# Layer-1 projections of a two-layer recurrent model as three float32r passes each, with x and the weights split ahead of time

**Trace summary.** How to read it: one execution, slowest core, us unless ns; L and a number is a source line. 1 busy time by engine, 2 the same in 40 slices (tenths; PEclk the granted TensorE clock), 3 DMA queues, 4 the chain that set the end, 5 groups by cost and what they waited for, 6 DMA issues and landing times. The chain is left out here.

```text
span 3276.8 us, 47767 instructions
## 1 busy us (share of the span) xinstructions
PE 2696.3 (82%) x16994; PEld 1748.3 (53%) x16994; DVE 1857.3 (57%) x5243; ACT 1684.0 (51%) x3718; POOL 727.2 (22%) x732
## 2 busy tenths in 40 slices
PE   5886799999994579999999999999999999983011
PEld 2443334433433446776777777777767776763010
DVE  2321777777761245555555555555555555554997
ACT  2443577777770055555555555555555555541110
POOL 3665021122112411111111111111111111101436
PEclk9988799999997789999999999999999999996555
DMA  2444433333314530000000000000000000001013
GB/s 80 155 134 130 128 116 107 108 109 110 107 50 153 180 110 3 3 3 10 3 11 3 4 9 4 3 11 3 11 3 4 9 3 4 3 4 62 26 40 114
DMA packets 127699, 174.34 MB, mean 53 GB/s; under 512 B 19312, under 2 KB 100592, under 8 KB 127344
## 3 DMA queue, kind: packets, MB, share of 16 engines
q1 hardware_dynamic: 119280, 162.43, 16.1%
q0 software_dynamic: 8192, 8.94, 1.0%
HBM read 115.21 MB, written 56.10 MB: 52 GB/s over the span
## 5 line engine op out<-in xcount | busy, mean ns | idle before, releaser
L732 DVE CUSTOM_DVE_ANT_0 a_masked<-ps,a_behind 128x128 bf16<-128x128 f32 (+3 forms) x1024 | 446.7, 487 | 138.8 <-PE ps L618 137.3
L704 ACT ACTIVATE a_p<-ps 128x1024 f32<-128x1024 f32 (+2 forms) x384 | 337.8, 881 | 150.3 <-PE ps L643 148.6
L1407 DVE TENSOR_TENSOR m_mem<-ps,m_mem 128x516 f32<-128x516 f32 x224 | 155.8, 695 | 392.8 <-PE ps L1153 392.8
L1038 POOL TENSOR_TENSOR m_pr<-m_pr,m_prec 128x512 f32<-128x512 f32 x128 | 133.0, 1039 | 988.0 <-DVE m_prec L1379 988.0
L1290 ACT ACTIVATE m_am<-ps,m_rd 64x128 f32<-64x128 f32 x896 | 251.5, 355 | 108.3 <-DVE m_rd L1396 106.0
L1153 PEld LDWEIGHTS ps<-m_delta,m_kn 128*128 128x128 f32 x1792 | 231.6, 193 | 139.1 <-issue 92.4
L618 PE MATMUL ps<-a_k,a_q 96*128 96x128 bf16 (+3 forms) x1024 | 233.1, 309 | 83.0 <-DVE a_rowmax L732 46.5
L1153 PE MATMUL ps<-m_delta,m_kn 128*128 128x129 f32 x1792 | 246.9, 280 | 24.8 <-DVE m_delta L1402 24.8
L1080 PE MATMUL ps<-m_xT,m_wk 128*128 128x512 f32 x512 | 262.2, 595 | 0.0
L1080 PE MATMUL ps<-m_xT,m_wq 128*128 128x512 f32 x512 | 243.2, 598 | 10.1 <-issue 8.8
L598 POOL DMA_DIRECT2D outs<-a_o x256 | 127.9, 506 | 547.9 <-ACT a_o L691 528.2
(11 more groups left out here) (238 smaller groups left out, 5053.0 us busy)
## 6 DMA issues: line engine op xcount, KB each, us to landing
parts<-p_part SPq DMA_DIRECT2D x192, 128.0 KB
a_q<-parts SPq DMA_DIRECT2D x64, 192.0 KB
a_k<-parts SPq DMA_DIRECT2D x64, 192.0 KB
values<-p_v SPq DMA_DIRECT2D x16, 544.0 KB, 4.7
a_v<-values SPq DMA_DIRECT2D x64, 136.0 KB
outs<-a_o POOLq DMA_DIRECT2D x256, 34.0 KB, 2.2
a_q<-parts SPq DMA_DIRECT2D x64, 128.0 KB
a_k<-parts SPq DMA_DIRECT2D x64, 128.0 KB
```

The source lines that it names most:

```text
L704: nc.scalar.activation(pt[u % 2][:, h0:h0 + n, START[k]:START[k + 1]], src, ACT.Exp, scale=float(HD) ** -0.5).then_inc(exp_done, 1)
L732: last = nc.vector.tensor_tensor_reduce(masked[:, to:to + wide], ps[:, 4 + at % 2, h * wide:(h + 1) * wide], behind[:, S - wide:S], 1.0, - ...
L1407: nc.vector.tensor_tensor(mem[:, :, :], region(0, WB), mem[:, :, :], ALU.add).then_inc(mem_ready, 1)
```

**Timings so far.**

| what | value |
|---|---|
| three executions | 3273.44, 3277.49, 3283.75 us; median 3277.49 |
| profiled execution | 3278.63 us, span 3276.8 us |
| TensorE (PE) busy | 2696.3 us, 82% of the span |
| VectorE (DVE) busy | 1857.3 us, 57% |
| ScalarE (ACT) busy | 1684.0 us, 51% |
| GpSimd (POOL) busy | 727.2 us, 22% |
| DMA | 174.34 MB, mean 53 GB/s |
| L1080, projections of q and k on PE | 243.2 + 262.2 us |
| L1059, projection of v on PE | 230.3 us |

**Computes.**

```python
x1 = x + attn0 * ffn0 * sigmoid(ffn0)        # layer 0, as the kernel gates it
xn = layernorm(x1)                           # no gain, no shift
q = (xn @ Wq).reshape(B, S, 16, 128)         # 256 -> 2048; k and v alike
k = (xn @ Wk).reshape(B, S, 16, 128)
v = (xn @ Wv).reshape(B, S, 16, 128)
for seg in range(8):                         # for each head, one after the other
    local = softmax(causal(qq @ kk.T / sqrt(128))) @ vv
    att   = (sigma_q @ mem) / (sigma_q @ z)
    out   = sigmoid(beta) * att + (1 - sigmoid(beta)) * local
    mem  += sigma_k.T @ (vv - (sigma_k @ mem) / (sigma_k @ z))
    z    += sigma_k.sum(axis=0)
s1 = concat(out) @ Wo
```

**Change tried.** float32r is a type of four bytes whose matmul goes through TensorE as one instruction. Each weight and x is split into hi (its value as float32r) and lo (the rest), and each product becomes three matmuls: hi x hi, hi x lo, lo x hi. The weights are split on GpSimd in the attention stage of layer 0 (24 pieces of 128 x 512, two instructions each) and stored to DRAM. x1 is normalised, turned, split and stored in the gate stage, which is unrolled and does ffn ahead of attn. The recurrence has the head groups outermost: it loads the split weights of a group once, and the split x of every window (1 MB, double buffered). The normalisation and the turning leave the recurrence. The layer-0 projection's semaphores are cleared and given back at its end.

```diff
@@ attend_layer0 @@
+            def split_raw(n):
+
+                r, at = raw[n % 2][:, :, :, :].rearrange("p i k n -> p i (k n)"), split[n % 2]
+                hi, lo = (at[:, :, a, :] if n < H else at[:, a, :, :] for a in range(2))
+                pool.wait_ge(raw_in, 32 * (n + 1))
+                if n >= 2:
+                    pool.wait_ge(w_stored[n % 2], 16 * (n // 2))
+                nc.gpsimd.tensor_copy(hi, r).then_inc(hi_ready, 1)
+                pool.wait_ge(hi_ready, n + 1)
+                nc.gpsimd.tensor_tensor(lo, r, hi, ALU.subtract).then_inc(lo_ready, 1)
+                pool.wait_ge(lo_ready, n + 1)
+                if n + 1 < N_SPLIT:
+                    load_raw(n + 1)
+                dst = wqk_dram[n] if n < H else wv_dram[(n - H) // KC, (n - H) % KC]
+                pool.dma_start(dst, at[:, :, :, :].rearrange("p i a n -> p (i a n)").bitcast(F32)).then_inc(w_stored[n % 2], 16)
+
...
+            load_raw(0)
             for u in range(NU):
+                if u < N_SPLIT:
+                    split_raw(u)
                 store(u)
...
@@ gate_layer0 @@
+            def store_turned(b):
+                sp.wait_ge(lo_ready, b + 1)
+                sp.dma_start(xt_dram[b], xT[b % PAR][:, :, :, :].rearrange("p a k n -> p (a k n)").bitcast(F32)).then_inc(xt_out[b % PAR], 16)
...
+            def turn_x(b):
+                pe.wait_ge(xn_ready, b + 1)
+                for c in range(KC):
+                    for k in range(NBLK):
+                        last = nc.tensor.transpose(turned(b)[:, c, k * P:(k + 1) * P], xn[:, k, c * P:(c + 1) * P], ident)
+                last.then_inc(xt_psum, 1)
...
+            def take_hi(b):
+                act.wait_ge(xt_psum, b + 1)
+                if b >= PAR:
+                    act.wait_ge(xt_out[b % PAR], 16 * (b // PAR))
+                nc.scalar.activation(xT[b % PAR][:, 0, :, :], turned(b), ACT.Copy).then_inc(hi_ready, 1)
...
+            def normalise(b):
+                dve.wait_ge(x1_ready, b + 1)
+                for k in range(NBLK):
+                    last = nc.vector.bn_stats(stats[:, k, :], x1[b % PAR][:, k, :])
+                last.then_inc(stat_ready, 1)
+                dve.wait_ge(stat_ready, b + 1)
+                for k in range(NBLK):
+                    last = nc.vector.bn_aggr(mv[:, k, :], stats[:, k, :])
+                last.then_inc(var_ready, 1)
+                dve.wait_ge(var_ready, b + 1)
+                dve.wait_ge(rstd_ready, b + 1)
+                if b:
+                    dve.wait_ge(xt_psum, b)
+                for k in range(NBLK):
+                    last = nc.vector.tensor_scalar(xn[:, k, :], x1[b % PAR][:, k, :], mv[:, k, 0:1], rstd[:, k:k + 1], ALU.subtract, ALU.mult)
+                last.then_inc(xn_ready, 1)
+
+            def take_lo(b):
+                dve.wait_ge(hi_ready, b + 1)
+                nc.vector.tensor_tensor(xT[b % PAR][:, 1, :, :], turned(b), xT[b % PAR][:, 0, :, :], ALU.subtract).then_inc(lo_ready, 1)
...
@@ recur_layer1 @@
-        wq, wk, wv = (t.sb("m_" + n, [P, KC, NGRP * GH * DK]) for n in ("wq", "wk", "wv"))
+        wqk = [t.sb(f"m_wqk{h}", [P, 2, 2, KC, DK], F32R) for h in range(GH)]
+        wv = t.sb("m_wv", [P, KC, 2, GH * DK], F32R)
...
-        xT = t.sb("m_xT", [P, KC, S])
+        xT = [t.sb(f"m_xT{n}", [P, 2, KC, S], F32R) for n in range(PAR)]
...
+                self.i, self.g, self.b, self.par = i, i // B, i % B, i % 2
...
-            for turn in range(B):
-                for n, m, o in windows(turn, turn == B - 1):
-                    window(n, m, o)
+            for i in range(NWIN):
+                window(Group(i), Group(i + 1) if i + 1 < NWIN else None, Group(i - 1) if i else None)
...
+            for i in range(NWIN):
+                m = Group(i)
+                if m.b == B - 1 and m.g + 1 < NGRP:
+                    sp.wait_ge(proj_ready, m.upto(2 * GH, 2))
+                    load_qk(m.g + 1, 0)
+                    sp.wait_ge(v_psum, m.upto(NBLK, NBLK))
+                    load_v(m.g + 1)
+                    for h in range(1, GH):
+                        sp.wait_ge(proj_ready, m.upto(2 * GH, 2 * h + 2))
+                        load_qk(m.g + 1, h)
+                if i + PAR < NWIN:
+                    sp.wait_ge(v_psum, m.upto(NBLK, NBLK))
+                    sp.wait_ge(proj_ready, m.upto(2 * GH, 2 * GH))
+                    load_x(i + PAR)
+                if i >= 2:
+                    store(Group(i - 2))
...
-            def turn_x(b, first=False):
-                pe.wait_ge(xn_ready, b + 1)
-                if not first:
-
-                    pe.wait_ge(qk_ready, (b * NGRP) * (2 * GH))
-                for c in range(KC):
-                    for k in range(NBLK):
-                        last = nc.tensor.transpose(ps[:, 2 + c, k * P:(k + 1) * P], xs[:, k, c * P:(c + 1) * P], ident)
-                last.then_inc(xt_psum, 1)
-
...
-                    pe.wait_ge(w_in, group_in(m.g))
-                    pe.wait_ge(xt_ready, m.b + 1)
+                    pe.wait_ge(x_in[m.par], 16 * (m.i // PAR + 1))
+                if bank == 2 and c == 0:
+                    pe.wait_ge(wqk_in[h], 16 * (m.g + 1))
                 if c == 0 and not (m.first and h == 0):
                     pe.wait_ge(qk_ready, m.upto(2 * GH, 2 * h + bank - 3))
-                weights = wq if bank == 2 else wk
-                last = nc.tensor.matmul(ps[:, bank, :], weights[:, c, m.head(h) * DK:(m.head(h) + 1) * DK], xT[:, c, :],
-                                        start=(c == 0), stop=(c == KC - 1))
+                hi, lo = (wqk[h][:, bank - 2, a, c, :] for a in range(2))
+                x_hi, x_lo = (xT[m.par][:, a, c, :] for a in range(2))
+                for n, (weights, x) in enumerate(((hi, x_hi), (hi, x_lo), (lo, x_hi))):
+                    last = nc.tensor.matmul(ps[:, bank, :], weights, x, start=(c == 0 and n == 0), stop=(c == KC - 1 and n == 2))
                 if c == KC - 1:
                     last.then_inc(proj_ready, 1)
 
             def project_v(m, k, bank):
-                product(ps[:, bank, :], [(xT[:, c, k * P:(k + 1) * P], wv[:, c, m.g * GH * DK:(m.g + 1) * GH * DK])
-                                         for c in range(KC)]).then_inc(v_psum, 1)
+                if k == 0:
+                    pe.wait_ge(wv_in, 16 * (m.g + 1))
+                blk = slice(k * P, (k + 1) * P)
+                product(ps[:, bank, :], [(xT[m.par][:, a, c, blk], wv[:, c, i, :])
+                                         for c in range(KC) for a, i in ((0, 0), (0, 1), (1, 0))]).then_inc(v_psum, 1)
```

More of the change, by code:

```diff
@@ L10 @@
 BF16 = mybir.dt.bfloat16
+F32R = mybir.dt.float32r
 ALU = mybir.AluOpType
@@ L550, in attend_layer0 @@
         ot = [t.sb(f"a_o{n}", [P, S]) for n in range(NOUT)]
+        raw = [t.sb(f"a_raw{n}", [P, 2, KC, DK]) for n in range(2)]
+        split = [t.sb(f"a_split{n}", [P, 2, 2, KC * DK], F32R) for n in range(2)]
+        raw_in, hi_ready, lo_ready = t.sem("a_raw_in"), t.sem("a_hi_ready"), t.sem("a_lo_ready")
+        w_stored = [t.sem(f"a_w_stored{n}") for n in range(2)]
         rowmax = t.sb("a_rowmax", [P, NBLK * GH])
@@ L599, in store, with load_raw @@
                                    ot[u % NOUT][h * QUAD:h * QUAD + HD + 1, :]).then_inc(o_stored[u % NOUT], 16)
+            def load_raw(n):
+                r = raw[n % 2]
+                if n < H:
+                    cols = slice(n * DK, (n + 1) * DK)
+                    for i, src in enumerate((A["Wq"], A["Wk"])):
+                        pool.dma_start(r[:, i, :, :], src[:, cols].rearrange("(k p) n -> p k n", p=P)).then_inc(raw_in, 16)
+                else:
+                    g, k = (n - H) // KC, (n - H) % KC
+                    for i in range(2):
+                        cols = slice((4 * g + 2 * i) * DK, (4 * g + 2 * i + 2) * DK)
+                        pool.dma_start(r[:, i, :, :].rearrange("p k n -> p (k n)"), A["Wv"][k * P:(k + 1) * P, cols]).then_inc(raw_in, 16)
+            def split_raw(n):
[13 more added lines that the diff above has]
+            load_raw(0)
             for u in range(NU):
+                if u < N_SPLIT:
+                    split_raw(u)
                 store(u)
+            for n in range(2):
+                pool.wait_ge(w_stored[n], 16 * N_SPLIT // 2)
             for n in range(NOUT):
@@ L762, in gate_layer0 @@
         g = [t.sb(f"g_g{p}", [P, 2 * S]) for p in range(PAR)]
+        xn = t.sb("g_xn", [P, NBLK, HID])
+        xT = [t.sb(f"g_xT{p}", [P, 2, KC, S], F32R) for p in range(PAR)]
+        stats, mv = t.sb("g_stats", [P, NBLK, 6]), t.sb("g_mv", [P, NBLK, 2])
+        rstd, power = t.sb("g_rstd", [P, NBLK]), t.sb("g_power", [P, NBLK])
         sums_in, inverted, inverse_out = (t.sem("g_" + n) for n in ("sums_in", "inverted", "inverse_out"))
-        loaded, x_in, x1_out = ([t.sem(f"g_{n}{p}") for p in range(PAR)] for n in ("loaded", "x_in", "x1_out"))
@@ L765, in gate_layer0 @@
```

(204 more changed lines are left out.)

101 lines of the change are left out of this document (36 added, 65 removed).

**After the run.** The kernel now needs 2.2% less time.

The changed kernel takes 3204.2 us (median of four executions, 3198.86 to 3205.74) against 3275.8 us of the kernel before in the same runs: a ratio of 0.978, with a 95% interval from 0.9767 to 0.9793. It is faster by 71.6 us; 3145 us was forecast, within 3075 to 3215 us. The profiled execution has a span of 3197.1 us.

The account below looks back on a forecast made before the run. The prediction took TensorE to bound the recurrence. Its sum was 3277 - 165 (products) - 20 (normalising) + 32 (waits) + 20 (gate) + 3 (attention) = 3147 us; it predicted 3145 us, range 3075 to 3215 us.

Parts of the forecast that it names:

- 165 us less 32 us for waits: Layer-1 recurrence: cheaper products save 5.1 us a window, 165 us in 32 windows; 32 us taken back for v products' waiting.
- TensorE bound, so shorter products pay: Layer-1 recurrence: TensorE busy 1364.55 of 1400 us, VectorE only 775.84 us, so TensorE sets the window of 55.4 us.
- The price of a pass, 0.215 us with its weight load hidden: Recurrence products: a float32r matmul is one such sweep; three take 0.64 us, saving 0.21 us a product.
- The waits, 1 us a window: Segments 1 and 3: shorter v products partly turn into waiting for VectorE's change, 1 us a window, 32 us taken back.
- 0.92 us of slack: Recurrence, between VectorE's change and TensorE's write: 0.92 us, so the q and k products' 0.64 us shrinkage fits.
- The normalising of x out of the recurrence, 20 us: Recurrence: normalising and turning of x leave it, about 3 us for each of seven batches, saving 20 us.
- a longer gate, 20 us: Gate stage: another 1 MB a batch, 8 MB, is 35 us at 227 GB/s, of which 20 us is counted as cost.
- attention 3 us: Attention stage: gets perhaps 3 us longer.
- The rival, passes that do not hide their weight load and cost 0.36 us each: Recurrence: three passes cost 1.08 us, 768 products add 169 us, giving 3449 us; chance of slower 0.11.

**Why the forecast held in direction, and where it was half off.**

The main cause of the outcome: a product of three float32r passes is cheaper on TensorE than a float32 product, and that is the whole gain. With every part of the change kept and only the products made float32 again, the kernel took 3275.7 us, as long as before; with the passes it takes 3204.2 us. The gain is 71.5 us (the two kernels ran in different sessions, each beside the kernel before: ratios 0.9998 and 0.978), where I counted 165 us less 32 us for waits, 133 us. Direction and range held, but the time lies only 11 us inside the range's upper end, and the size is about half of the forecast's.

Some words for what follows. The layer-1 recurrence runs in 32 windows of eight segments. TensorE reads the memory, VectorE computes a change and ScalarE copies what was read, and TensorE writes the memory. Between read and write TensorE makes three products of q and k in each even segment, a fourth behind the write, and four products of v in segments 1 and 3. A pass is one float32r matmul of 512 columns. A write is held where it waits for another engine and not for TensorE's own work.

**TensorE bound, so shorter products pay: right, but not for every product.** Leaving out the third pass, a third of the passes, gave only 45 us, where their 24 x 32 matmuls at 0.229 us are 176 us. TensorE's busy share of 97% was true and still no proof that all of its work lay on the path.

**The price of a pass, 0.215 us with its weight load hidden: the step that failed most.** The weight load is nearly hidden, but a pass costs more than half a float32 instruction. TensorE's weight loads of the changed kernel (start, duration from the first load's start to the last one's end, number) show it.

```profile
2005.84 1.94 PEld L1195 LDWEIGHTS ps<-m_xT,m_wqk 128*128 128x128 f32 x9
2008.83 0.54 PEld L1195 LDWEIGHTS ps<-m_xT,m_wqk 128*128 128x128 f32 x3
2010.87 2.60 PEld L1181 LDWEIGHTS ps<-m_wv,m_xT 128*128 128x128 f32 x12
```

Nine more loads take 2.60 - 0.54 = 2.06 us, 0.229 us a pass, so three passes take 0.69 us (the step from three to nine loads alone gives 0.233 us). I had 0.64 us; the float32 product takes 0.86 us, so a product saves 0.17 us and not 0.21.

The first pass of a group costs 0.09 us more: the second starts 0.32 us after it, as TensorE's single rows show.

```profile
2005.86 0.48 PE L1195 MATMUL ps<-m_xT,m_wqk 128*128 128x512 f32 x1
2006.18 0.40 PE L1195 MATMUL ps<-m_xT,m_wqk 128*128 128x512 f32 x1
```

Counted with that, four products of q and k save 3.42 - 2.97 = 0.45 us where nothing is held (2.57 + 0.85 us with float32 products in the new layout, 2.19 + 0.78 us with passes), and four products of v 3.44 - 2.84 = 0.60 us. I had counted 0.86 us for each four. Four groups at 0.45 and two at 0.60 us are 3.0 us a window. Some 0.08 us come back at the front of most groups, where the first pass starts 0.81 us after the last float32 group's start and not 0.89: eight times a window, 0.64 us. With ScalarE's copy and VectorE's change halved, the write of segments 4 and 6 is still held by 0.12 us in the kernel with passes. That gives 3.0 + 0.64 - 0.24 = 3.4 us a window, 109 us in 32, and the measured times agree in the main: float32 products take 3252.2 us and passes 3146.6 us, 105.6 us, not 165. This one term was up to 59 us too large, which is as much as the whole forecast missed by (3204.2 - 3145 = 59.2 us). That the two agree so well is chance: the misses of the other terms, below, cancel within a few us, and the forecast of 3145 us was itself 2 us under its own sum of 3147.

The Trainium skill, "TensorE: Matmul & The Clock Gate", section "Wait — 56ns, not 53.3ns?", gives 215.7 ns from one 512-column matmul to the next at the full clock. The float32 products agree with it (3.43 us for four products of four sweeps, 0.214 us a sweep); the float32r passes do not, at 0.229 us. The Trainium skill, "FP8 and Floating Point Precision", section "TensorE Precision Notes", has true float32 as four passes through the array, and the same 0.214 us agrees. Why a float32r pass takes longer than one such sweep is open.

**The waits, 1 us a window: right in sum, half wrong in place.** I said that the q and k products had 0.92 us of slack in front of the write, because VectorE's change was ready that early, and that only the v products would lose. The row that I passed over is ScalarE's, in the timeline of the kernel before (with the first row of the q and k products and the write):

```profile
2006.48 1.88 PE L1080 MATMUL ps<-m_xT,m_wq 128*128 128x512 f32 x4
2007.94 1.12 ACT L1290 ACTIVATE m_am<-ps,m_rd 64x128 f32<-64x128 f32 x4
2009.21 1.13 PE L1153 MATMUL ps<-m_delta,m_kn 128*128 128x129 f32 x8
```

The copy ends at 2009.06, and the write started at 2009.21. The write lands in the banks that this copy reads, so there was no slack at all. In the changed kernel the copy ends at 2033.92 and the write starts at 2034.07, the same 0.15 us later: the q and k products in front of the write in segments 4 and 6 save nothing (2.83 us now, 2.73 us before), while those of segments 0 and 2 save all of theirs (2.19 us and 2.57). With the copy cut to two heads of four, and TensorE untouched, the changed kernel took 3171.5 us, 33 us less; the kernel before gained 20 us by the same cut, so it was held there too, by less.

The v products did lose, as I had said: 0.15 us in each of two segments (3.00 us against 2.85 us with the change halved), and the work behind the held write starts 0.11 us later as well (1.00 us after it and not 0.89). By the traces that is some 0.6 us a window, and the q and k products lose about as much. In all, what the passes bring shrinks by holding from 105.6 to 71.5 us: 34 us, beside my 32. It is a lower bound, since even with the halvings the write of segment 4 comes 2.31 us after the products' start, and that of segment 0 after 2.19 us. The sum came out right although one of its two places had been ruled out, so that part is luck.

**The normalising of x out of the recurrence, 20 us; a longer gate, 20 us; attention 3 us: right as a sum.** The kernel with float32 products in the new layout took 0.9998 of the time before. By the traces the gate costs more: the first projection starts 25.4 us later, of which 1 us in the attention. The gate's batches went from 13.9 us (3 MB) to 17.9 us (4 MB) apart (from the first to the eighth batch's first matmul, (1124.5 - 1027.3) / 7 and (1148.5 - 1023.3) / 7), at a data rate of 227 and 228 GB/s between 1040 and 1080 us. The recurrence gives it back: in the kernel before, windows that carried the work on x were 1.1 to 1.5 us longer than the 54.8 us of the others, and three in four did, which is 28 us in seven batches.

**The rival, passes that do not hide their weight load and cost 0.36 us each: not met.** They cost 0.229 us.

**What to carry to other kernels.**

When work on an engine that looks full is made cheaper, look at each place where that work stands in front of a dependent step, and list everything that the step waits for: the data that it reads, and the reader of the memory that it overwrites. The last of these sets what comes free, and an engine busy for three fifths of the time, as ScalarE was here (727.80 of 1200 us), can be it, by what stands ahead in its own order. A cut of one suspect's work by half, with the rest untouched, shows in one run whether it holds the path.

**What the runs showed of the hardware.**

At a granted clock of 1.00, a float32r matmul of 512 columns with its own 128 x 128 weights follows the one before it after 0.229 us; a float32 product of the same size is two instructions and takes 0.86 us. Three float32r passes thus cost four fifths of a float32 product (0.69 of 0.86 us), not three quarters. A group of passes between float32 matmuls takes some 0.09 us more, once for the whole group: two passes take 0.55 us up to the float32 matmul behind them, three 0.78 us and twelve 2.85 us, so 0.23 us a pass and 0.09 us besides. The extra lies between the first pass and the second (0.32 us apart), and the first pass starts 0.08 us sooner after a group of float32 matmuls than a float32 product does (0.81 and 0.89 us), so the border costs next to nothing in all.

A write of PSUM that waits for a ScalarE copy starts 0.14 to 0.15 us after the copy's end: in the kernel before (2009.06 to 2009.21), in the changed one (2033.92 to 2034.07) and with the copy halved (2024.50 to 2024.64).
